# Reading the key-row reduction one loop step later in a GNN attention kernel

## What was changed

The order of VectorE's work within a loop step. `rd` of step `s` now reduces tile `s - 1` in place of tile `s`, and stands ahead of `lb`, the block's bias addition, which reads the logits of 16 tiles. `pick` now comes ahead of both. `pv` now stands behind the first group of block operations, that is after `fwd1`, `carries` or `fwd2`, and ahead of `back1`, `growth` or `back2`. No instruction, shape or wait count is altered.

```diff
                 if s < T:
                     pr(s)
+                if at == 3:
+                    pick(b_)
+                if 1 <= s <= T:
+                    rd(s - 1)
                 if at == 0:
                     lb(b_)
-                if at == 3:
-                    pick(b_)
-                if 0 <= s - DEL < T:
-                    pv(s - DEL)
-                if s < T:
-                    rd(s)
                 if at == 1:
                     fwd1(b_)
                 if at == 2:
                     add_pens(b_)
                     carries(b_)
                 if at == 3:
                     fwd2(b_)
+                if 0 <= s - DEL < T:
+                    pv(s - DEL)
                 if at == 1:
                     back1(b_)
                     spread(b_)
```

## The program it belongs to

```python
x = layernorm(x)                       # 6250 nodes, 512 columns
q, k, v = x @ Wq + bq, x @ Wk + bk, x @ Wv + bv     # 8 heads of 64
logits = einsum('ehd,ehd->eh', q[rows] / 8, k[cols]) + att_bias
row_max = segment_max(logits, rows)
p = exp(logits - row_max[rows])
y = segment_sum(p / denom[rows] * v[cols], rows)    # denom = segment_sum(p)
out = x_in + y @ Wo + bo               # then a per-row decode, three small layers, one-hot adds
```

## Baseline

| | before |
|---|---|
| time, median of 3 | 3580.53 us (3578.31 to 3583.87) |
| profiled execution: its own time, its span | 3580.53 us, 3578.7 us |
| VectorE (DVE) busy in the span | 3059.6 us (85%) |
| TensorE (PE) busy | 3009.2 us (84%) |
| GpSimd (POOL) busy | 2207.8 us (62%) |
| ScalarE (ACT) busy | 2012.5 us (56%) |
| DVE busy between 2000 and 2500 us | 490.73 us of 500 |
| POOL busy in the same 500 us | 352.69 us |
| granted TensorE clock there | 1.00 |

### Profiler output for the unedited kernel

How to read it: one execution, slowest core, us unless ns; L and a number is a source line. 1 busy time by engine, 2 the same in 40 slices (tenths; PEclk the granted TensorE clock), 3 DMA queues, 4 the chain that set the end, 5 groups by cost and what they waited for, 6 DMA issues and landing times.

```text
span 3578.7 us, 51375 instructions
## 1 busy us (share of the span) xinstructions
PE 3009.2 (84%) x11473; PEld 1706.9 (48%) x11598; DVE 3059.6 (85%) x9713; ACT 2012.5 (56%) x6900; POOL 2207.8 (62%) x2509
## 2 busy tenths in 40 slices
PE   6898888887881688888888888888888888879999
PEld 4554455544540244444444444444444444445554
DVE  9887777777763699999999999999999999967775
ACT  6332222222220278878778787787887878854433
POOL 0477777777775466767767677677676776621111
PEclk9899888888885799999999999999999999999999
DMA  6443333333424877777777777777777777712211
GB/s 197 96 123 103 106 99 106 108 101 103 110 86 158 247 231 226 234 228 228 235 224 232 232 230 233 222 232 234 225 236 227 228 235 226 218 39 71 71 65 59
DMA packets 260358, 614.15 MB, mean 172 GB/s; under 512 B 71155, under 2 KB 81727, under 8 KB 259802
## 3 DMA queue, kind: packets, MB, share of 16 engines
q0 software_dynamic: 144832, 443.72, 41.7%
q1 hardware_dynamic: 108878, 154.32, 14.5%
q10 hardware_dynamic: 6348, 12.80, 1.0%
HBM read 549.77 MB, written 60.93 MB: 171 GB/s over the span
## 4 chain that ended last, share of the span: by engine, by line
DVE 35%; POOL 21%; issue 18%; PE 15%; DMA 7%; DVEq 3%; another core or an unknown queue 2%; ACT 0%; ACTq 0%; SPq 0%; POOLq 0%
POOL rec_scratch L612 20%; DVE big L1242 11%; DVE big L1356 10%; DMA big<-kv_scratch,small 7%; PE banks L1873 5%; DVE small L1248 4%; PE banks L1902 4%; PE banks L1831 2%; DVE big L1331 2%; DVE big L973 1%; DVEq L1349 1%; PE banks L1916 1%; DVEq L1356 1%; PE banks L1701 1%
## 5 line engine op out<-in xcount | busy, mean ns | idle before, releaser
L782 ACT ACTIVATE big<-big,small 128x65 f32<-128x65 f32 x5824 | 1426.6, 342 | 0.0
L633 POOL DMA_INDIRECT big<-kv_scratch,small x832 | 842.3, 1012 | 602.3 <-DVE small L1248 557.0
L612 POOL DMA_INDIRECT rec_scratch<-big,small x782 | 768.4, 983 | 340.4 <-issue 237.7
L1831 PE MATMUL banks<-big,small 128*128 128x260 f32 x3328 | 900.7, 393 | 62.5 <-DVE big L1356 46.8
L1779 PE MATMUL banks<-big,small 128*128 x1664 | 885.0, 614 | 48.9 <-DVE big L1242 18.8
L1831 PEld LDWEIGHTS banks<-big,small 128*128 128x128 f32 x3328 | 589.7, 189 | 636.4 <-issue 576.8
L1356 DVE SCALAR_TENSOR_TENSOR big<-big,loS,banks 128x520 f32 x832 | 621.8, 747 | 34.0 <-DVE big L1342 20.3
L1701 PE MATMUL banks<-big 128*128 128x512 f32 (+1 forms) x1176 | 614.3, 671 | 19.7 <-DVE big L963 19.7
L1242 DVE TENSOR_TENSOR big<-banks,big 128x512 f32<-128x512 f32 x832 | 568.3, 683 | 33.0 <-DMA big<-kv_scratch,small 18.3
L1248 DVE TENSOR_REDUCE small<-big 128x8 f32<-128x512 f32 x832 | 564.3, 678 | 0.6
L639 POOL TENSOR_SCALAR small<-iotaF,small 128x128 f32<-128x128 f32 x832 | 528.2, 635 | 49.7 <-PE banks L1831 24.1
(11 more groups left out here) (254 smaller groups left out, 2932.5 us busy)
## 6 DMA issues: line engine op xcount, KB each, us to landing
rowR<-lo_rows SPq DMA_DIRECT2D x97, 256.0 KB
big<-src_rows SPq DMA_DIRECT2D x97, 256.0 KB, 3.9
big<-in_x_dram SPq DMA_DIRECT2D x96, 256.0 KB, 3.0
big<-kv_scratch,small POOLq DMA_INDIRECT x832, 5.1
rec_scratch<-big,small POOLq DMA_INDIRECT x782
kv_scratch<-big SPq DMA_DIRECT2D x48, 260.0 KB
q_scratch<-big SPq DMA_DIRECT2D x48, 256.0 KB
kv_scratch<-big SPq DMA_DIRECT2D x48, 256.0 KB
```

What stands on the lines that cost most here:

```text
L612: e.indirect_dma_start(recd, bass.IndirectOffsetOnAxis(ap=ridx[:, c % 4, j:j + 1], axis=0), rec[:, 8 * c + j, :], None).then_inc(s_sc[c % ...
L633: e.indirect_dma_start(KV[:, vat(t):vat(t) + YW + D], None, KVd, bass.IndirectOffsetOnAxis(ap=recB[b_ % 4][:, t % 16, 9:10].bitcast(i32), ...
L782: ins = e.activation(heads(Vr(t), h, h + 1), heads(Vr(t), h, h + 1), ACT.Copy, scale=ph[:, h:h + 1])
L1831: ins = e.matmul(YB[t % 2][:, i, :], oh[t % 4], Vr(t)[:, 260 * i:260 * i + 260], start=True, stop=True)
```

## On the chip

Slower: a run takes 2.5% more time than it did.

| | before | after |
|---|---|---|
| time, median | 3580.94 us (4 runs, 3578.31 to 3583.87) | 3671.36 us (4 runs, 3668.38 to 3674.9) |
| ratio, 95% interval | | 1.0252 (1.0235 to 1.027): slower |
| span of the profiled execution | 3578.7 us | 3666.4 us |
| DVE busy in the span | 3059.6 us | 3067.0 us |
| DVE busy between 2000 and 2500 us | 490.73 us | 473.92 us |

The spans differ by 87.7 us, and the idle time of DVE ahead of `pr` by 92.3 us. Most of that idle time is ended by a gather's landing. In the view of who waited for whom on DVE, over the whole span (total us, times, longest us), the kernel after has

What follows compares the result with a forecast made beforehand. The prediction took VectorE as packed in the edge stage at 1.99 us a step, with the buffer ring as second limit. 3580 + 106 (ring) + 30 (late landings) - 10 (filled gaps) = about 3706 us, range 3630 to 3780 us.

Steps and rivals of the forecast that it cites:

- the later release of the ring's key buffers: Edge stage: rd behind the next pr frees a gather's buffer 1.86 us later; landing 0.68 us after pr is due.
- The size of one wait: Plain steps of the edge stage: the ring asks for 6.65 us over three steps, where VectorE needs 5.97.
- How often the ring binds: Steps 4 to 7 and 9 to 15: one and two three-step windows, 3 x 0.68 us x 52 blocks = 106 us.
- The window in steps 4 to 7: First plain run of a block: one window of three steps in which the ring binds, costing 0.68 us.
- Late landings: Gathers whose landings spread up to 7.2 us now cost time: some 30 us added, as an estimate.
- the ring's term: Waits for gathers in the edge stage: 106 us for the windows plus some 30 us for late landings.
- The filled gaps: pv between dependent operations in three steps a block hides at most 34 us; less lb's loss, 10 us gain counted.
- The other side: Gathers issued less densely land near 4.1 us, the ring never binds: about 3560 us; chance of faster by over 0.2% 0.08.

## Review

### Why the prediction was nearly right, and 35 us too high

The forecast was 3706 us (3630 to 3780); the measured time is 3671.36 us. That is 90 us slower than before, where 125 us were forecast.

**The main cause is the later release of the ring's key buffers.** A gather may start only when `rd`, the reduction of the key row, has ended for the tile four before it. The change put that `rd` behind the next step's `pr`, the product with the keys, 1.86 us later. The gathers then landed after VectorE wanted them: its waits for gathers rose from 18.3 to 105.6 us, against a difference of 90 us in time. With the release alone delayed by one step, and VectorE's order left as it was, the kernel took 3704.86 us. With the new order kept, and the ring dealt out so that a gather overwrites keys one tile older (called the looser ring here), it took 3554.44 us.

**The size of one wait: right, but for a tenth of a microsecond.** The forecast was that the ring asks for 6.65 us from one `pr` to the `pr` three steps later, where VectorE needs 5.97 us: the `pr`, the `rd`, 0.27 us to the gather, 5.1 us to landing. The trace after has a `pr` at 2343.99 and the one three steps on at 2350.64, after a wait: 6.65 us. Over the 150 waits of a `pr` for its gather between 1500 and 3000 us the median is 6.9 us: the gathers that were waited for landed in 5.2 us by the median, and 0.09 us pass from landing to `pr`, which the forecast left out. Over all gathers the landing did not change (median 5.1 us in both).

As a check from outside the trace: the Trainium skill, in "DMA: Bandwidth & Descriptors", section "Anatomy of one DMA — SWDGE (gpsimd) path", gives a DMA issued from GpSimd as 2.0 us plus its bytes over 436 GB/s, which for the 528,384 bytes of a gather (128 rows of 1032 float32) is an estimate of 3.2 us. By that figure the ring would never have bound. The trace does not agree: no gather between 1450 and 3050 us landed in under 4.1 us, and the measured 5.1 us is what decides.

**How often the ring binds: right in sum, wrong in place.** A block is 16 steps of VectorE's loop, 0 to 15, with one `pr` in each; steps 0 to 3 hold the scans and other work of the block, and a rescaling stands between steps 7 and 8. The forecast counted three windows of three steps in a block in which the ring binds, one in steps 4 to 7 and two in steps 9 to 15, 106 us in all. Measured from the start of an output addition to the start of the `pr` behind it, the waits cost 106.7 us (85.3 us of listed idle time, the rest overlap that a waiting `pr` loses). But they lie elsewhere: steps 4 to 7 showed 0.04 us of idle time a block, and steps 8 to 15 with step 0 showed 1.64 us. The window in steps 4 to 7 failed for two reasons. Step 5 holds two more operations (2.32 us against 1.99 us), so that the `pr` of step 7 comes 6.37 us behind that of step 4; and the gather of step 7, which starts 3.2 us behind the gather ahead of it, lands in 4.3 us by the median, where that of step 10 takes 5.2 us. In return the plain run behind the rescaling is longer than was counted: from the `pr` of step 8 to that of step 0 are eight steps. That the two errors cancel is luck.

**Late landings: not worth 30 us.** This is one of the two terms that failed. The addition for the spread of landings was an estimate, and the 106.7 us already hold whatever late landings cost; only 7.0 us more came ahead of the first 24 `pr`. With both, the ring's term is about 114 us where 136 were forecast; the looser ring, with the order of the change, gives 117 us for it. Windows are not independent: a wait delays the `pr` of the next two tiles as well, so their gathers, already let go, have the same extra time.

**The filled gaps: right in sign, too small.** This is the other term that failed. The forecast allowed 10 us for `pv`, the scaling of one head of values, standing between dependent operations, net of `lb`, the bias addition, which now follows its `rd`. On the looser ring, where hardly a wait hides it, the kernel with the new order is 26 us faster than the kernel before. By step that is 0.08 to 0.14 us in each of the three scan steps, 0.18 us at the rescaling, which was not foreseen, and 0.19 us lost at `lb`, together 17 us over 52 blocks; the rest lies in the other steps. In the change itself about the same gain is there: the waits cost 114 us, and the spans differ by 87.7 us.

**The other side, about 3560 us, rested on gathers that land faster when issued less densely.** In part they do. Between 1500 and 3000 us, the 200 gathers of the kernel after that started 2.75 us or more behind the gather ahead of them landed in 4.6 us by the median, the 413 closer ones in 5.2 us; in the kernel before it was 4.5 us for 166 and 5.2 us for 474. This goes by the traces alone; no run changed the spacing by itself. Where the waits lie it was not enough: in steps 12 to 15 and 0 the gathers after start 1.8 to 2.6 us apart by the medians and land in 5.1 to 5.3 us, and over all gathers the least landing, 4.1 us, and the median, 5.1 us, stayed as they were. The time of 3560 us was a real one all the same: it is about what the same order takes when the ring does not bind (3554.44 us).

### What to carry to other kernels

Before an operation is moved, ask which buffers it frees and who waits for them: here a reduction that cost VectorE the same 0.6 us in either place held back a gather 1.86 us longer, and the ring had 1.18 us to spare. Compute the loop of the ring (last reader, issue, landing, first reader) beside the busy time of the engine, and compare them in the densest stretch of the schedule, step by step, since every lengthened step gives the transfers time back. Take the landings by their place in the schedule, too: here their medians ran from 4.3 to 5.3 us by step, where the median of all was 5.1 us. And when a reordering loses, look whether its release can be separated from its gain: one line, the dealing of the slots, turned 90 us slower into 26 us faster.

### What the hardware showed that was not expected

An indirect gather on GpSimd seems to delay some of VectorE's operations, and only those that start in a certain part of it. The gather's own instruction lasts 1.02 us. In the kernel with the old order, and with a gather overwriting keys one tile older, 211 `pv` (both operands in SBUF) between 1500 and 3000 us started 0.36 to 0.55 us behind a gather's start; 175 of them ended 0.81 us behind it, whenever they had begun, and in the kernel before all 18 did. A `pv` that starts 0.60 us behind is not delayed, and neither is one that starts early. In the change with `rd` put ahead of `pr`, 367 `pv` started within 0.30 us of a gather's start and none took over 0.23 us, as here:

```profile
2326.06 1.02 POOL L633 DMA_INDIRECT big<-kv_scratch,small  x1 [0.32 <-DVE small L1248]
```

```profile
2326.30 0.22 DVE L1331 TENSOR_TENSOR big<-big,small 128x65 f32<-128x65 f32 x1
```

`pr` and the output additions, which have one operand in PSUM, are not delayed: 190 `pr` of the kernel after started 0.36 to 0.55 us behind a gather's start and took 682 ns by the mean, the others 683 ns; 270 output additions of the change with `rd` ahead of `pr` took 747 ns there, the others 748 ns. The run with the most delayed `pv`, the old order with the keys of a gather one tile older, was 23 us slower than before although VectorE waited for gathers only 2.7 us in it.

The Trainium skill, in "SBUF — State Buffer", section "SBUF: two separate sides", describes a port pair that GpSimd shares with VectorE operations of two SBUF inputs, as a lock held for a whole instruction. For `pv` the traces agree with an exclusive hold, and with `pr` and the output additions being free of it. They differ in its length: a delayed `pv` ends at 0.81 us and by itself takes 0.21 us, so it is let go about 0.60 us behind the gather's start, 0.4 us before the gather's instruction ends, and one that starts within 0.30 us is not held at all. There the measurement decides.

The output addition behind a block's rescaling sat idle for 0.4 us each time in the order of before (20.3 us, 51 times) and 0.2 us in all runs of the new order (10.7 us, 51 times, in the kernel after). Both need the rescaling's result; why `pv` ahead of it instead of `rd` halves the idle time was not found.
